# Order of the gate and up matmuls in a fused attention and feed-forward kernel

## The chip, the cores and the metric

The kernel runs on one core of one Trainium2 chip. The metric is the device time of one execution in microseconds, as the median of several runs.

## The reference

The kernel computes a gated cross-attention layer and, on its result, a gated feed-forward with quantized activations and ternary weights. The feed-forward is what the change touches. In `x`, 16 x 256 tokens have 512 features; the hidden width I is 2048.

```python
def bit_linear(x, w):                      # int8-like activations, ternary weights
    qx = activation_quant(x)               # round(x * 127 / rowmax(|x|)), scaled back
    qw = weight_quant(w)                   # round(w / mean|w|) clipped to -1..1, scaled back
    return einsum('bsh,oh->bso', qx, qw)

h = silu(bit_linear(x, w_gate)) * bit_linear(x, w_up)
h = rms_norm(h, ln_weight)
h = bit_linear(h, w_down)
x = x + tanh(g_ffn) * h                    # after: x = x + tanh(g_xattn) * attention(layernorm(x), ctx)
```

## The kernel before

Attention runs first and writes its result to DRAM; then the ternary feed-forward weights are transposed in SBUF, and the feed-forward goes through 32 tiles of 128 tokens. In each tile the gate and the up products (contraction 512, in KD = 4 blocks of 128) are made for 4 blocks c of 512 hidden columns. Gate and up have two PSUM banks each, used in turn. ScalarE makes the SiLU of a gate bank (line 1217), VectorE multiplies it with the up bank (line 1301), GpSimd applies the norm's weight (line 1154), and ScalarE sums the squares (line 1202). Once the tile's four blocks are in, the hidden row is rounded on ScalarE (lines 1194 and 1209), transposed by DMA, and used as the stationary side of 16 down matmuls. TensorE's order in a step is blocks 0, 1, 2 of tile t, the down product of tile t - 2, and block 3 of tile t; every other engine has a fixed order too, which mixes neighbouring tiles.

Of the kernel before, what the change touches and what calls it, by code (L numbers as in the profile page):

```python
# [979 lines left out]
def feed_forward(nc, sh, x1, gate, ln_weight, out):  # L980
# [3 lines left out]
    KD, KI = D // P, I // P  # L984
# [8 lines left out]
    with ExitStack() as ctx:  # L993
# [3 lines left out]
        def sem(name):  # L997
            return ctx.enter_context(nc.semaphore(name))


        wgT = sh.r["o"][:, 0, :].bitcast(BF16).rearrange("p (k n) -> p k n", k=KD)
        wuT = sh.r["o"][:, 1, :].bitcast(BF16).rearrange("p (k n) -> p k n", k=KD)
# [22 lines left out]
        Gp, Up, Yp = ps[0:2], ps[2:4], ps[6]  # L1025
# [8 lines left out]
        g_done, u_done, silu_done, h_done, sq_done, z_done = (sem(n) for n in ("g_done", "u_done", "silu_done", "h_done", "sq_done", "z_done"))  # L1034
# [13 lines left out]
        def wait(e, s, v):  # L1048
            if not isinstance(v, int) or v > 0:
                e.wait_ge(s, v)  # L1050

        def run(e, step):


            step(0, 0, (1, 1, 1, 0, 0))
            step(1, 1, (1, 1, 1, 1, 0))

            step(2, 0)
            step(3, 1)
            with e.Fori(4, TILES - 2, 2) as t:  # L1060
                step(t, 0)
                step(t + 1, 1)
            step(TILES - 2, 0, (0, 1, 1, 1, 1))
            step(TILES - 1, 1, (0, 0, 1, 1, 1))
            step(TILES, 0, (0, 0, 0, 1, 1))
            step(TILES + 1, 1, (0, 0, 0, 0, 1))

        def x_landed(t, i):

            return 8 * t + (16 if i == 0 else 8)  # L1070
# [326 lines left out]
        @block.tensor  # L1397
        def _(pe):
            pe.wait_ge(ident_done, 1)
            for j in range(3):  # L1400
                t_view = sh.tern[j].rearrange("p (t n) -> p t n", t=NROW[j])
                for g in range(GROUP):
                    n = GROUP * j + g
                    if n >= TURN_BANKS:

                        last_in = n - TURN_BANKS
                        pe.wait_ge(wturned_act if last_in % 2 else wturned_dve, last_in // 2 + 1)
                    dst = ps[n % TURN_BANKS][:, :].bitcast(BF16)
                    for a in range(4):
                        for two in range(2):  # L1410
                            if j < 2:
                                src, at = t_view[:, 2 * g + two, a * P:(a + 1) * P], a * 2 + two
                            else:
                                src, at = t_view[:, a, (2 * g + two) * P:(2 * g + two + 1) * P], two * 4 + a
                            last = nc.tensor.transpose(dst[:, at * P:(at + 1) * P], src, ident[:, :])
                    last.then_inc(wturned, 1)

            def gate_up(t, i, c):
                n = NC * t + c
                if c == 0:  # L1420
                    wait(pe, xT_in[i], x_landed(t, i))
                for w, bank, gone, done in ((wgT, Gp, silu_done, g_done), (wuT, Up, h_done, u_done)):
                    wait(pe, gone, n - 1)
                    for k in range(KD):
                        last = nc.tensor.matmul(bank[c % 2][:, :], xT[:, i, k, :], w[:, k, c * CH:(c + 1) * CH], start=(k == 0), stop=(k == KD - 1))  # L1425
                    last.then_inc(done, 1)

            def down(t):
                wait(pe, y_out, t)
                wait(pe, hT_in, 32 * (t + 1))  # L1430
                for k in range(KI):
                    last = nc.tensor.matmul(Yp[:, :], hT[:, k, :], wdT[:, k, :], start=(k == 0), stop=(k == KI - 1))  # L1432
                last.then_inc(y_done, 1)

            pe.wait_ge(wturned_dve, 3 * GROUP // 2)
            pe.wait_ge(wturned_act, 3 * GROUP // 2)

            def step(t, i, has=(1, 1, 1, 1, 1)):
                _, x1_, now, last, last2 = has
                if now:  # L1440
                    gate_up(t, i, 0)
                if now:
                    gate_up(t, i, 1)
                    gate_up(t, i, 2)
                if last2:
                    down(t - 2)
                if now:
                    gate_up(t, i, 3)

            run(pe, step)  # L1450
# [29 lines left out]
```

## Time and profile before

| What | Before |
|---|---|
| Median of 3 runs | 2381.1 us (2379.97 to 2381.68) |
| Profiled execution: its own time | 2378.45 us |
| Its span | 2376.7 us |
| Mean granted TensorE clock | 0.979 |
| Busy, whole span: TensorE matmul, VectorE, ScalarE, GpSimd | 93%, 67%, 54%, 14% |
| 2100 to 2200 us (feed-forward): TensorE matmul, VectorE, ScalarE, GpSimd | 95.14, 82.17, 75.15, 73.32 us of 100 |
| Granted clock in 2100 to 2200 us | 1.00 |
| Gate and up matmuls (line 1425) | 1024 recorded, 239.9 us busy |

The span is the profiled execution as the trace shows it. Busy shares of the whole span average the attention (to about 1950 us) with the feed-forward. Matmuls are pipelined and their recorded durations overlap, so TensorE's pace is read better from the starts of matmuls than from its busy time. Line numbers are those of the kernel above.

### The profile page before, as it was taken

Reading aid. Unit: us, or ns where it says so; the run is one execution under the profiler, and the core shown is the slowest. Engines: PE = TensorE matmul, PEld = TensorE weight load, DVE = VectorE, ACT = ScalarE, POOL = GpSimd, SP = SyncE. Lnnn points to the kernel's source line nnn. Section 1 sums busy time; section 2 is a strip of 40 time slices with the busy share of each in tenths; the row PEclk is TensorE's granted clock in tenths of the full one; section 3 lists DMA queues with packets and bytes.
Section 4 is the critical chain, followed back from the end, with each engine's and each line's share of the span. In section 5 each row is a group of like instructions: output and inputs, shape, how many; then the busy total and the mean of one; then the engine's idle time right before and its main releaser. Section 6 shows DMA issues by size and latency. Waiting matters only on the chain. (4 is left out here: it accounts for less than half of the span.)

```text
span 2376.7 us, 52775 instructions
## 1 busy us (share of the span) xinstructions
PE 2206.3 (93%) x16576; PEld 1507.7 (63%) x16576; DVE 1583.3 (67%) x4000; ACT 1288.0 (54%) x2556; POOL 342.3 (14%) x392
## 2 busy tenths in 40 slices
PE   2279999999999999999999999999999987999997
PEld 1157686767777776768686867676768654333332
DVE  3476575757566666666575766666657477888885
ACT  4445363645444444545363545453536596777775
POOL 0100000000000000000000000000000004777774
PEclk9689999999999999999999999999999998999999
DMA  7210000000000000000100010101000452444443
GB/s 263 99 54 9 28 9 26 9 26 9 26 9 26 18 18 18 18 26 9 35 0 35 0 35 0 35 0 35 0 19 1 178 196 70 102 106 105 102 104 75
DMA packets 129977, 114.84 MB, mean 48 GB/s; under 512 B 87824, under 2 KB 87824, under 8 KB 128784
## 3 DMA queue, kind: packets, MB, share of 16 engines
q1 hardware_dynamic: 129936, 114.32, 16.0%
q8 instruction: 23, 0.38, 0.1%
q14 instruction: 18, 0.15, 0.0%
HBM read 76.55 MB, written 16.78 MB: 39 GB/s over the span
## 5 line engine op out<-in xcount | busy, mean ns | idle before, releaser
L848 PE MATMUL ps<-xcT,w_q 128*128 (+1 forms) x3072 | 378.5, 273 | 19.7 <-DVE w_q L633 19.7
L848 PE MATMUL ps<-xcT,w_k 128*128 (+1 forms) x3072 | 380.9, 274 | 0.0
L862 PE MATMUL ps<-w_v,xcT 128*128 (+1 forms) x1536 | 348.4, 384 | 34.8 <-DVE w_v L633 16.4
L466 ACT ACTIVATE QK<-ps 128x512 f16<-128x512 f32 x256 | 155.1, 606 | 360.0 <-PE ps L848 360.0
L848 PEld LDWEIGHTS ps<-xcT,w_q 128*128 (+1 forms) x3072 | 300.4, 98 | 68.4 <-issue 20.2
L904 PE MATMUL ps<-w_o,VO 128*128 128x512 f16 x1536 | 334.6, 379 | 1.9 <-DVE VO L707 1.9
L848 PEld LDWEIGHTS ps<-xcT,w_k 128*128 (+1 forms) x3072 | 301.8, 98 | 36.4
L453 ACT ACTIVATE Pf<-ps,nb_,bscl 128x256 f32<-128x256 f32 x512 | 286.0, 571 | 30.0 <-DVE nb_ L680 25.9
L862 PEld LDWEIGHTS ps<-w_v,xcT 128*128 (+1 forms) x1536 | 151.5, 99 | 208.6 <-issue 22.4
L461 ACT ACTIVATE PT<-ps 128x1024 f16<-128x1024 f16 x256 | 264.8, 1034 | 29.0 <-PE ps L885 27.5
L612 DVE SCALAR_TENSOR_TENSOR VO<-ps,VO 128x512 f32 (+1 forms) x128 | 88.1, 691 | 277.8 <-ACT VO L397 277.8
L904 PEld LDWEIGHTS ps<-w_o,VO 128*128 128x128 f16 x1536 | 150.2, 98 | 179.2 <-DVE VO L707 2.2
L1425 PE MATMUL fps<-w_o,xT 128*128 128x512 bf16 x1024 | 239.9, 382 | 7.9 <-DMA xT<-xq 1.5
L695 DVE SCALAR_TENSOR_TENSOR Ps<-Pf,rinv,Ps 128x256 f16<-128x256 f32 x512 | 239.0, 507 | 9.1
L874 PE MATMUL ps<-QK 128*128 128x256 f16 x1536 | 211.2, 274 | 32.9 <-DVE QK L701 31.8
L397 ACT ACTIVATE VO<-ps 128x512 f32 (+1 forms) x128 | 76.1, 596 | 292.6 <-PE ps L862 292.6
L893 PE MATMUL ps<-PT,VO 128*128 128x256 f16 x1536 | 209.5, 273 | 2.9 <-ACT PT L461 2.9
L339 POOL TENSOR_TENSOR split<-xraw,split 128x512 f16<-128x512 f32 x32 | 40.7, 1292 | 1151.7 <-ACT split L386 1151.7
L1425 PEld LDWEIGHTS fps<-w_o,xT 128*128 128x128 bf16 x1024 | 93.3, 98 | 149.4 <-DVE hf L1301 28.3
L701 DVE SCALAR_TENSOR_TENSOR QK<-ps,QK 128x512 f16<-128x512 f32 x256 | 175.6, 686 | 13.0 <-ACT QK L466 13.0
L678 DVE TENSOR_REDUCE mx<-ps 128x2 f32<-128x512 f32 x256 | 174.6, 682 | 2.0 <-PE ps L874 1.5
L874 PEld LDWEIGHTS ps<-QK 128*128 128x128 f16 x1536 | 138.3, 98 | 51.4 <-DVE QK L701 38.1
(132 smaller groups left out, 2725.9 us busy)
## 6 DMA issues: line engine op xcount, KB each, us to landing
xraw<-in_x_dram SPq DMA_DIRECT2D x16, 512.0 KB, 3.5
craw<-in_ctx_dram SPq DMA_DIRECT2D x16, 512.0 KB, 3.5
VO<-in_L_xattn_Wo_dram SPq DMA_DIRECT2D x8, 1024.0 KB, 7.2
resid<-in_x_dram SPq DMA_DIRECT2D x16, 512.0 KB, 3.5
x<-resid SPq DMA_DIRECT2D x16, 512.0 KB, 2.8
out_dram<-x1t SPq DMA_DIRECT2D x32, 256.0 KB, 2.4
x1t<-x SPq DMA_DIRECT2D x26, 256.0 KB, 2.9
w_o<-in_L_xattn_Wv_dram SPq DMA_DIRECT2D x4, 1024.0 KB, 11.2
```

Source lines behind the costliest of these rows:

```text
L453: last = nc.scalar.activation(Pf[:, i % 2, t, :], Sp[i % 2][:, t * S:(t + 1) * S], ACT.Exp, bias=nb_[:, i % 2, t:t + 1], scale=bscl[:, 0:1 ...
L461: nc.scalar.activation(PT[:, :, :, :].rearrange("p a t q -> p (a t q)"), PTp16[:, :], ACT.Copy).then_inc(pt_out, 1)
L466: nc.scalar.activation(QK[:, i % 2, HI, :], QKp[i % 2][:, :], ACT.Copy, scale=PROJ_SCALE).then_inc(qk_hi, 1)
L678: nc.vector.tensor_reduce(mx[:, i % 2, :], Sp[i % 2][:, :].rearrange("p (t k) -> p t k", t=NT), AX.X, ALU.max).then_inc(mx_done, 1)
L695: last = nc.vector.scalar_tensor_tensor(Ps[:, i % 2, LO, t, :], Pf[:, i % 2, t, :], rinv[:, i % 2, t:t + 1], Ps[:, i % 2, HI, t, :], ALU.m ...
L701: nc.vector.scalar_tensor_tensor(QK[:, i % 2, LO, :], QKp[i % 2][:, :], PROJ_SCALE, QK[:, i % 2, HI, :], ALU.mult, ALU.subtract).then_inc( ...
L848: last = nc.tensor.matmul(QKp[i % 2][:, side * S:(side + 1) * S], w[:, pw, kt, bass.ds(h * P, P)], xcT[:, bass.ds(par, 1), side, pm, kt, : ...
L862: last = nc.tensor.matmul(MISC[t][:, :], xcT[:, bass.ds(par, 1), 1, pm, kt, t * P:(t + 1) * P].rearrange("p a q -> p (a q)"), w_view["v"][ ...
L874: last = nc.tensor.matmul(Sp[i % 2][:, t * S:(t + 1) * S], QK[:, i % 2, pq, t * P:(t + 1) * P], QK[:, i % 2, pk, S:2 * S], start=((pq, pk) ...
L893: last = nc.tensor.matmul(Op[:, 0:S], V[:, pv, kt, bass.ds(h * P, P)], PT[:, pp, kt, :], start=(kt == 0 and (pv, pp) == PAIRS[0]), stop=(k ...
L904: last = nc.tensor.matmul(MISC[t][:, :], OT[:, h, po, t * P:(t + 1) * P], wo_view[:, pw, h, :], start=(h == 0 and (po, pw) == PAIRS[0]), s ...
L1425: last = nc.tensor.matmul(bank[c % 2][:, :], xT[:, i, k, :], w[:, k, c * CH:(c + 1) * CH], start=(k == 0), stop=(k == KD - 1))
```

## The change

In each block c the eight matmuls are reordered. Before: four gate matmuls (k = 0 to 3), then four up matmuls. After: gate and up alternate for each k, so that both matmuls that take `xT[:, i, k, :]` as their stationary side stand next to each other. Both waits for free banks stand ahead of the first matmul. The semaphores `g_done` and `u_done` are raised by the seventh and the eighth matmul, which write the last part of each bank.

```diff
                 if c == 0:
                     wait(pe, xT_in[i], x_landed(t, i))
-                for w, bank, gone, done in ((wgT, Gp, silu_done, g_done), (wuT, Up, h_done, u_done)):
-                    wait(pe, gone, n - 1)
-                    for k in range(KD):
+                wait(pe, silu_done, n - 1)
+                wait(pe, h_done, n - 1)
+                for k in range(KD):
+                    for w, bank, done in ((wgT, Gp, g_done), (wuT, Up, u_done)):
                         last = nc.tensor.matmul(bank[c % 2][:, :], xT[:, i, k, :], w[:, k, c * CH:(c + 1) * CH], start=(k == 0), stop=(k == KD - 1))
-                    last.then_inc(done, 1)
+                        if k == KD - 1:
+                            last.then_inc(done, 1)
```

## Rows read from the trace of the kernel before

**Rows 1.** Timeline, all engines, one steady tile: start us, us, engine, line, operation.

```profile
2151.39 3.63 PE L1432 MATMUL fps<-VO,hT 128*128 128x512 bf16 x16 [0.35 <-DMA hT<-w_q]
...
2154.85 7.68 PE L1425 MATMUL fps<-w_o,xT 128*128 128x512 bf16 x32
...
2156.75 0.67 ACT L1217 ACTIVATE sg<-fps,xdq 128x512 f32<-128x512 f32 x1
...
2160.68 0.75 DVE L1301 SCALAR_TENSOR_TENSOR hf<-fps,xdq,sg 128x512 f32<-128x512 f32 x1 [0.72 <-ACT sg L1217]
...
2161.49 0.55 PEld L1425 LDWEIGHTS fps<-w_o,xT 128*128 128x128 bf16 x4 [0.40 <-DVE hf L1301]
...
2162.91 3.41 PE L1432 MATMUL fps<-VO,hT 128*128 128x512 bf16 x15 [0.38 <-DMA hT<-w_q]
```

**Rows 2.** Timeline, all engines, the last tile's block 3.

```profile
2350.62 1.89 PE L1425 MATMUL fps<-w_o,xT 128*128 128x512 bf16 x8
...
2351.68 0.69 ACT L1217 ACTIVATE sg<-fps,xdq 128x512 f32<-128x512 f32 x1 [0.72 <-PE fps L1425]
```

## The prediction

> In the steady feed-forward a token tile takes 2162.91 - 2151.39 = 11.52 us from one down product to the next [rows 1]. TensorE isn't quite the limit: sixteen down matmuls take 2154.85 - 2151.39 = 3.46 us, 0.216 us each, so the tile's 48 need 10.4 us, and 1.1 us are waits [rows 1].
>
> The change keeps all matmuls. It moves two moments in each block. The up bank's wait for the product of two blocks earlier now stands ahead of all eight matmuls instead of ahead of the last four; and the gate bank is complete after seven matmuls instead of four. At the end of the kernel, SiLU starts 1.06 us after the first of eight matmuls [rows 2]; three more matmuls make that about 1.71 us.
>
> This closes a ring through ScalarE. Block 3 starts; 1.71 us later its SiLU may start; from there ScalarE's order (integers, square, SiLU of the next tile's block 0) and VectorE's product lead to the release of block 2, 2161.49 - 2156.75 = 4.74 us [rows 1]; block 2 now runs whole behind that release, 1.73 us; the down product takes 3.46 us, and the next block 3 starts. The sum is 11.64 us, and 11.86 us if the first matmul stands 0.22 us behind the released load, my estimate. Before, the ring was 0.65 + 0.87 = 1.52 us shorter and had slack. So a tile takes 0.12 to 0.34 us more; over about 30 steady tiles, with half a microsecond at the end, that is 4 to 11 us.
>
> The strongest way to no slowdown: the waits that already idle TensorE for 1.1 us a tile take the shift up whole, because the 4.74 us shrink when SiLU comes later, and the kernel ends at 2381 us.
>
> In the other direction, a later SiLU could also hold up VectorE's order, which feeds GpSimd, and each tile would lose most of a microsecond.
>
> I predict 2389 us, 8 us more, with a range of 2380.5 to 2404 us. Chances: faster by over 0.2% 0.07, within 0.2% 0.24, slower by over 0.2% 0.69.

## The result, and the profile after

The kernel got slower by four tenths of a per cent.

| What | Before | With the change |
|---|---|---|
| Median of 6 runs each | 2380.43 us (2378.51 to 2381.68) | 2390.07 us (2388.57 to 2393.21) |
| Ratio, 95% interval | | 1.0042 (1.0029 to 1.0054) |
| Profiled execution / its span | 2378.45 / 2376.7 us | 2393.21 / 2391.4 us |
| First down product to the thirtieth, divided by 29 | (2347.17 - 2014.13) / 29 = 11.48 us | (2359.30 - 2018.26) / 29 = 11.76 us |
| Mean granted clock | 0.979 | 0.977 |

The page of the changed kernel has the same number of matmuls and of weight loads, and the busy times hardly move. The first fence is from the page of the kernel before, the second from that of the changed kernel (engine, busy us, share, count; then the gate and up matmuls, now line 1426).

```profile
PE 2206.3 (93%) x16576; PEld 1507.7 (63%) x16576; DVE 1583.3 (67%) x4000; ACT 1288.0 (54%) x2556; POOL 342.3 (14%) x392
...
L1425 PE MATMUL fps<-w_o,xT 128*128 128x512 bf16 x1024 | 239.9, 382 | 7.9 <-DMA xT<-xq 1.5
```

```profile
PE 2202.6 (92%) x16576; PEld 1515.5 (63%) x16576; DVE 1581.9 (66%) x4000; ACT 1295.9 (54%) x2556; POOL 342.6 (14%) x392
...
L1426 PE MATMUL fps<-w_o,xT 128*128 128x512 bf16 x1024 | 237.3, 380 | 35.9 <-DVE hf L1301 33.9
```

Matmul work stayed, idle time grew: these matmuls had 7.9 us of idle time ahead of them before, and have 35.9 us now, 33.9 of them ended by the product on VectorE. The tables of stretches show the same in the steady part (us, then busy us of each engine, granted clock, DMA share, GB/s): TensorE 91.51 of 100 us (second row) where it was 95.14 (first row), at a granted clock of 1.00 in both.

```profile
2100.00:2200.00 100.00, 95.14 (x418) 37.62 (x416) 82.17 (x218) 75.15 (x131) 73.32 (x78) 1.00 0.44 104
```

```profile
2100.00:2200.00 100.00, 91.51 (x414) 39.20 (x413) 80.58 (x217) 75.39 (x125) 72.38 (x78) 1.00 0.42 99
```

Not all of that fall is lost time: with both waits moved ahead alone, an experiment below, TensorE's busy time falls to 92.56 us while a tile takes as long as before. The starts of the matmuls are the measure.

The timeline of one steady tile of the changed kernel answers to [rows 1]. All engines are in it:

```profile
2150.98 5.51 PE L1426 MATMUL fps<-w_o,xT 128*128 128x512 bf16 x24
...
2152.69 0.69 ACT L1217 ACTIVATE sg<-fps,xdq 128x512 f32<-128x512 f32 x1 [0.77 <-PE fps L1426]
...
2153.28 1.99 ACT L1209 ACTIVATE w_q<-w_k 128x1024 bf16<-128x1024 f32 x2
...
2155.17 0.62 ACT L1202 ACTIVATE junk<-hf 128x512 bf16<-128x512 f32 x1
...
2155.78 0.67 ACT L1217 ACTIVATE sg<-fps,xdq 128x512 f32<-128x512 f32 x1
...
2156.64 0.75 DVE L1301 SCALAR_TENSOR_TENSOR hf<-fps,xdq,sg 128x512 f32<-128x512 f32 x1 [1.59 <-PE fps L1426]
...
2157.51 1.42 PEld L1426 LDWEIGHTS fps<-w_o,xT 128*128 128x128 bf16 x8 [1.51 <-issue]
...
2157.54 1.89 PE L1426 MATMUL fps<-w_o,xT 128*128 128x512 bf16 x8 [1.05 <-DVE hf L1301]
...
2159.26 3.62 PE L1434 MATMUL fps<-VO,hT 128*128 128x512 bf16 x16
...
2162.72 3.62 PE L1426 MATMUL fps<-w_o,xT 128*128 128x512 bf16 x16
```

This is a closed ring. Block 3 starts at 2150.98; its SiLU waits for TensorE and starts 1.71 us later; ScalarE then makes the integers, a square and the next tile's SiLU of block 0 without a pause; the product of block 0 follows, and only its end lets block 2 start, 4.85 us after the SiLU of block 3. Block 2 takes 1.72 us, the down product 3.46 us, and the next block 3 starts at 2162.72. The sum is 1.71 + 4.85 + 1.72 + 3.46 = 11.74 us, the tile's time. Before, the down product waited for its transposed input (0.38 us, [rows 1]); that wait is gone here, since TensorE now comes later than the data.

The list of waits between 2000 and 2340 us (us in total, times, longest) says the same, with one trap:

```profile
ACT sg L1217 <- PE fps L1426: 50.9, 59, 1.1
...
DVE hf L1301 <- PE fps L1426: 39.3, 25, 1.6
PE fps L1426 <- DVE hf L1301: 32.0, 30, 2.3
```

The SiLU waits for TensorE 59 times, which in the kernel before it did not do at all in this stretch. The second row should not be believed as it stands. The product at 2156.64 follows the SiLU of 2155.78 by 0.86 us, as it did before the change; that SiLU, not a matmul, came last.

### The profile page after: what moved, and what is told of

It reads as the page before. It is cut to its first block and busy times, and to the rows that moved or that the text cites. A ratio compares the mean times of both kernels' runs of the same rounds, so it can differ in the third digit from the quotient of the medians.

```text
span 2391.4 us, 52896 instructions
## 1 busy us (share of the span) xinstructions
PE 2202.6 (92%) x16576; PEld 1515.5 (63%) x16576; DVE 1581.9 (66%) x4000; ACT 1295.9 (54%) x2556; POOL 342.6 (14%) x392
## 5 line engine op out<-in xcount | busy, mean ns | idle before, releaser
L1426 PE MATMUL fps<-w_o,xT 128*128 128x512 bf16 x1024 | 237.3, 380 | 35.9 <-DVE hf L1301 33.9
L701 DVE SCALAR_TENSOR_TENSOR QK<-ps,QK 128x512 f16<-128x512 f32 x256 | 175.7, 686 | 14.6 <-ACT QK L466 14.6
```

The lines of the kernel that those rows point to most:

```text
L701: nc.vector.scalar_tensor_tensor(QK[:, i % 2, LO, :], QKp[i % 2][:, :], PROJ_SCALE, QK[:, i % 2, HI, :], ALU.mult, ALU.subtract).then_inc( ...
```

## The experiments

The theory: the loss is one ring that needs two things at once, a gate bank that is complete three matmuls later, and a whole block, not half of one, behind the release of the up bank. Rival A says that the early wait alone costs; rival B, that the late SiLU alone costs, whatever the bank waits for; rival C, that alternating banks and weights costs TensorE something itself. All ratios are against the kernel before, run on the same chip beside them.

### Both waits ahead, everything else as before

```diff
-                for w, bank, gone, done in ((wgT, Gp, silu_done, g_done), (wuT, Up, h_done, u_done)):
-                    wait(pe, gone, n - 1)
+                wait(pe, silu_done, n - 1)
+                wait(pe, h_done, n - 1)
+                for w, bank, done in ((wgT, Gp, g_done), (wuT, Up, u_done)):
                     for k in range(KD):
                         ...
                     last.then_inc(done, 1)
```

> Old order of the matmuls (four gate, four up), but both bank waits stand ahead of the eight; the gate bank is still complete after four. Theory (a ring needs both parts: late gate and whole block behind the product's release): the ring is 11.74 - 0.65 = 11.09 us, under the 11.5 us that a tile took before, so nothing changes: 2380 to 2382 us, tile 11.5 us. Rival A (the early wait alone costs, since TensorE stands still longer at each release): tile about 11.75 us, 2388 to 2390 us.

Measured: 2382.32 us against 2379.44 us, ratio 1.0009 (1.0001 to 1.0018). TensorE's timeline:

```profile
2143.10 3.62 PE L1433 MATMUL fps<-VO,hT 128*128 128x512 bf16 x16
2146.56 3.62 PE L1426 MATMUL fps<-w_o,xT 128*128 128x512 bf16 x16
2150.84 1.89 PE L1426 MATMUL fps<-w_o,xT 128*128 128x512 bf16 x8 [0.67 <-DVE hf L1301]
2152.89 1.89 PE L1426 MATMUL fps<-w_o,xT 128*128 128x512 bf16 x8 [0.17 <-DVE hf L1301]
2154.62 3.62 PE L1433 MATMUL fps<-VO,hT 128*128 128x512 bf16 x16
```

The product makes TensorE wait twice a tile here, and yet a tile takes 2154.62 - 2143.10 = 11.52 us, (2350.04 - 2017.31) / 29 = 11.47 us on average. Waits that are seen need not cost, and TensorE's busy time fell without a loss as well:

```profile
2100.00:2200.00 100.00, 92.56 (x417) 39.30 (x416) 82.29 (x215) 78.35 (x135) 73.89 (x78) 1.00 0.44 103
```

The median lies 0.3 us above the range expected. Its 2.9 us are not in the tiles: in the profile the feed-forward, from its first matmul to the end of the span, took 2380.5 - 1992.43 = 388.1 us against 2376.7 - 1989.54 = 387.2 us before. Where they come from stays open. The tile's time is as expected, and rival A falls.

### The gate reported late, everything else as before

```diff
-                for w, bank, gone, done in ((wgT, Gp, silu_done, g_done), (wuT, Up, h_done, u_done)):
+                for w, bank, gone in ((wgT, Gp, silu_done), (wuT, Up, h_done)):
                     wait(pe, gone, n - 1)
                     for k in range(KD):
                         ...
-                    last.then_inc(done, 1)
+                        if bank is Up and k == KD - 2:
+                            last.then_inc(g_done, 1)
+                last.then_inc(u_done, 1)
```

> Old order and old waits, but the gate bank is reported complete only by the seventh matmul (the third of up). Theory: the ring is 1.71 + 4.85 + 0.86 + 3.46 = 10.9 us, under 11.5 us, so the steady tile keeps 11.5 us; only start and end get later, by one to three microseconds: 2381 to 2384 us. Rival B (the later SiLU alone pushes ScalarE's and VectorE's order, whatever the bank waits): tile about 11.75 us, 2388 to 2391 us.

Measured: 2381.98 us against 2379.44 us, ratio 1.0011 (1.0003 to 1.0020). TensorE's timeline:

```profile
2140.82 3.63 PE L1434 MATMUL fps<-VO,hT 128*128 128x512 bf16 x16 [0.38 <-DMA hT<-w_q]
2144.28 7.67 PE L1425 MATMUL fps<-w_o,xT 128*128 128x512 bf16 x32
2152.38 3.63 PE L1434 MATMUL fps<-VO,hT 128*128 128x512 bf16 x16 [0.42 <-DMA hT<-w_q]
```

The picture is that of the kernel before, wait for the transposed input included; the average tile takes (2348.53 - 2015.13) / 29 = 11.50 us. Rival B falls. In the kernel before, the SiLU of block 3 started 2156.75 - 2154.85 = 1.90 us after the block's first matmul [rows 1], since ScalarE was busy until then; a gate that lets it start after 1.71 us holds nothing up. In the profile the feed-forward took 2379.9 - 1990.08 = 389.8 us, 2.7 us more than before: 0.5 us at its start, 0.4 us in the 29 tiles and 1.8 us at its end, about the 2.5 us of the median.

### Both parts, in the old order of the matmuls

The edit is shown against the changed kernel, as are those of the two experiments behind it.

```diff
                 wait(pe, silu_done, n - 1)
                 wait(pe, h_done, n - 1)
-                for k in range(KD):
-                    for w, bank, done in ((wgT, Gp, g_done), (wuT, Up, u_done)):
+                for w, bank in ((wgT, Gp), (wuT, Up)):
+                    for k in range(KD):
                         ...
-                        if k == KD - 1:
-                            last.then_inc(done, 1)
+                        if bank is Up and k == KD - 2:
+                            last.then_inc(g_done, 1)
+                last.then_inc(u_done, 1)
```

> Old order of the matmuls, with both bank waits ahead and the gate reported by the seventh matmul: the change's timing without its alternation. Theory: as the change, tile 11.74 us, 2389 to 2391 us. Rival C (the alternation of the two banks or weight sides costs TensorE something itself): 2381 to 2384 us.

Measured: 2390.96 us against 2379.44 us, ratio 1.0045 (1.0032 to 1.0058). TensorE's timeline:

```profile
2142.24 1.89 PE L1426 MATMUL fps<-w_o,xT 128*128 128x512 bf16 x8 [1.02 <-DVE hf L1301]
2143.96 3.62 PE L1435 MATMUL fps<-VO,hT 128*128 128x512 bf16 x16
2147.41 5.50 PE L1426 MATMUL fps<-w_o,xT 128*128 128x512 bf16 x24
2153.98 1.89 PE L1426 MATMUL fps<-w_o,xT 128*128 128x512 bf16 x8 [1.06 <-DVE hf L1301]
```

A tile takes 2153.98 - 2142.24 = 11.74 us, as in the changed kernel, with four gate matmuls followed by four up matmuls. Rival C falls: the alternation itself neither costs nor saves. Neither part costs a steady tile anything alone, and together they cost all of it.

### The change with four banks for up

```diff
-        Gp, Up, Yp = ps[0:2], ps[2:4], ps[6]
+        Gp, Up, Yp = ps[0:2], ps[2:6], ps[6]
...
-                wait(pe, h_done, n - 1)
+                wait(pe, h_done, n - 3)
```

The matmul and the product index the up banks by c instead of c % 2.

> The change, with four PSUM banks for up instead of two, so that a block waits for the product of four blocks earlier and only for the SiLU of two blocks earlier. Theory: block 2 is released by the SiLU of block 0 instead of its product, about 0.9 us earlier, the ring is about 10.9 us, the tile goes back to 11.5 us and the kernel to 2381 to 2384 us. Rival B and rival C: the tile stays at about 11.75 us, 2388 to 2391 us.

Measured: 2383.17 us against 2379.44 us, ratio 1.0015 (1.0006 to 1.0024). TensorE's timeline:

```profile
2141.14 3.63 PE L1434 MATMUL fps<-VO,hT 128*128 128x512 bf16 x16 [0.46 <-DMA hT<-w_q]
2144.60 5.34 PE L1426 MATMUL fps<-w_o,xT 128*128 128x512 bf16 x24
2150.28 1.90 PE L1426 MATMUL fps<-w_o,xT 128*128 128x512 bf16 x8 [0.34 <-ACT sg L1217]
2152.64 3.63 PE L1434 MATMUL fps<-VO,hT 128*128 128x512 bf16 x16 [0.45 <-DMA hT<-w_q]
```

Block 2 is now released by a SiLU after a pause of 0.34 us instead of by a product after 1.05 us, the down product waits for its DMA again, and the average tile is back at (2348.78 - 2015.47) / 29 = 11.49 us. All the alternation is still in; taking the product out of the ring gave the steady loss back.

### The change with the ring one matmul longer

```diff
+                    order = ((wgT, Gp, g_done), (wuT, Up, u_done))
-                    for w, bank, done in ((wgT, Gp, g_done), (wuT, Up, u_done)):
+                    for w, bank, done in (order[::-1] if k == KD - 1 else order):
```

> The change, with the last two matmuls of each block swapped, so that the gate bank is complete after the eighth matmul and the up bank after the seventh. Theory: the ring gets one matmul longer, 11.74 + 0.22 = 11.96 us, and nothing else moves: 29 steady tiles add 6.3 us to the change, 2396 to 2398 us. If another chain had taken over as the limit of the changed kernel (products on VectorE held up by their up banks or by the order of their queue), a gate later by one matmul would move the tile by less than 0.1 us and the kernel by under 3 us: 2390 to 2393 us.

Measured: 2395.84 us against 2379.14 us, ratio 1.0074 (1.0057 to 1.0091). TensorE's timeline, then a row of its waits between 2000 and 2340 us:

```profile
2109.20 1.89 PE L1427 MATMUL fps<-w_o,xT 128*128 128x512 bf16 x8 [1.27 <-DVE hf L1301]
2110.92 3.62 PE L1435 MATMUL fps<-VO,hT 128*128 128x512 bf16 x16
...
2121.15 1.89 PE L1427 MATMUL fps<-w_o,xT 128*128 128x512 bf16 x8 [1.23 <-DVE hf L1301]
2122.88 3.62 PE L1435 MATMUL fps<-VO,hT 128*128 128x512 bf16 x16
```

```profile
DVE hf L1301 <- ACT sg L1217: 50.3, 30, 1.9
```

A tile takes 2122.88 - 2110.92 = 11.96 us, as the sum of the ring said: one matmul of 0.22 us in the ring is 0.22 us per tile. The median is 0.2 us under the range expected. And the product's wait now bears the name of the SiLU, since the up bank is ready first, which bears out the reading of the misleading row in the changed kernel.

## Why the kernel got slower, and why the forecast held

The cause: the change, alternating gate and up matmuls behind both waits, completes the gate bank after the seventh matmul of a block instead of the fourth, and puts all eight matmuls, instead of four, behind the product that frees the up bank. Together these make a ring through TensorE, ScalarE, VectorE and back that takes 11.74 us, where the kernel before needed 11.48 us a tile on average. 29 such intervals make 29 x (11.76 - 11.48) = 8 us of the measured 9.6 us (2380.4 to 2390.1 us, ratio 1.0042, interval 1.0029 to 1.0054).

**The limit before.** The forecast said that TensorE, with 10.4 us of matmuls in a tile of 11.5 us, was not quite the limit and that the shorter ring had slack. This held. With both waits ahead of the block alone the average tile took 11.47 us, with the late gate alone 11.50 us; each shortened ring stands under a floor of about 11.5 us. What sets that floor was not tested. A chain of VectorE's and GpSimd's fixed orders is a guess, with VectorE busy for 82 of 100 us; it fits that VectorE's reductions waited for GpSimd's results for 27.7 to 30.3 us in total between 2000 and 2340 us in the four kernels at the old pace, and for 14.6 us in the changed one.

**The ring.** Blocks 0 to 3 are the four groups of eight gate and up matmuls of a tile; the down product stands between blocks 2 and 3. The forecast put 1.71 us from the start of block 3 to its SiLU, 4.74 us from there to the release of block 2, 1.73 us for block 2 and 3.46 us for the down product, 11.64 to 11.86 us. The trace shows 1.71, 4.85 (4.82 to the weight load and 0.03 more to the first matmul), 1.72 and 3.46 us, 11.74 us. The upper end rested on an estimate of 0.22 us from the released weight load to the matmul, which was 0.03 us; the lower end took 4.74 us for what was 4.82 us to the load. With both parts of the change put into the old order of the matmuls the tile also took 11.74 us and the kernel 2391.0 us, so the alternation has no cost or gain of its own; with the gate one matmul later still the tile took 11.96 us and the kernel 2395.8 us.

**No slowdown, if the existing waits took up the shift.** The forecast gave a time within 0.2% a chance of 0.24. It named as its reason that the 4.74 us would shrink when the SiLU comes later; they did not shrink but measured 4.82 us. TensorE's waits of 1.1 us a tile were slack under another chain's 11.5 us, and they did not take up the whole shift, as the ring came to 11.74 us. With either half of the change alone it would have come true, with 2382.3 and 2382.0 us against 2379.4 us for the kernel before.

**A larger loss, if the late SiLU held up VectorE's order.** It did not happen. With the late gate alone the steady tile was unchanged, and in the changed kernel VectorE still waits 1.59 us ahead of the product of block 0.

**The step that was mis-sized: the ends.** The forecast gave half a microsecond at the end and nothing at the start. In the two profiled executions the stretch from the thirtieth down product to the end of the span grew from 2376.7 - 2347.17 = 29.5 us to 2391.4 - 2359.30 = 32.1 us, and the stretch from the first feed-forward matmul to the first down product from 24.6 to 25.4 us. Of the 2.6 us, 0.65 us are the later SiLU of the last block (1.71 instead of 1.06 us after its first matmul), and 1.2 us are the last two down products, which ran longer at a lower granted clock. The other 0.7 us lie in the stretch from the start of VectorE's last instruction to the end of the span, which holds the store, and cannot be put down to the change: this stretch took 3.2 us in four of the seven profiles and 3.9 to 4.1 us in the other three, the short time also with the gate one matmul later still (3.18 us), the long one also with the waits ahead alone (4.07 us).

The medians of other kernels speak for longer ends, though not strictly. With the late gate alone start and end grew by 2.3 us together in the profile and the kernel's median by 2.5 us; in the changed kernel with four up banks by 3.2 and 3.7 us; in both, the tiles were nearly as before. But with the waits ahead alone the median grew by 2.9 us too (interval 0.2 to 4.3 us), with start and end only 1.2 us longer, 0.8 us of it in the store. Differences of two or three microseconds between medians are therefore not all explained.

In the two profiles of before and after, the 8.0 us between the first and the thirtieth down product are 6.4 us of the ring (29 x 0.22) and 1.6 us of tiles that ran off the steady time before the change (10.92 us for the first) and less so now (11.58 us). With 0.8 us at the start and 2.6 us at the end the feed-forward got 11.3 us longer there; the medians differ by 9.6 us, with an interval of 7 to 13 us. The forecast of 8 us more, with 0.12 to 0.34 us a tile, came out inside its range because the steady tiles, whose time it had right, are most of the loss. It came out low: beside the ends, it left out the 1.6 us of the tiles that were not steady.

**What the four banks say.** With four PSUM banks for up and the alternation kept, the average tile took 11.49 us and the kernel 2383.2 us against 2379.4 us. The pause of 1.05 us that repeats in each tile of the changed kernel was a shortage of buffers. The Trainium skill, "Perfetto Trace Analysis", section "Optimization Strategy", reads consistent bubbles so: the same gap repeating on the engine that should be saturated "can mean there isn't enough SBUF/PSUM for the next tile to be allocated". The traces agree: with the added banks the pause is 0.34 us and waits for a SiLU. The same page of the Trainium skill, section "Matmul Optimizations", advises that all eight PSUM banks be used; here seven instead of five banks repaired the changed kernel, but made it no faster than the kernel before, whose tile also takes 11.5 us.

## What to carry to other kernels

Before matmuls of two accumulation groups are interleaved, add up the ring: when the first group is complete, what its reader must do, and how much matmul work now stands behind the bank that this reader frees; compare the sum with the present time per tile, not with zero. Two moves that each fit into the slack can cost when made together, so test them apart and together. A wait in the trace is a cost only if its ring is the longest: with both waits moved ahead alone, TensorE waited 0.67 and 0.17 us a tile for the product and the tile took 11.5 us as before.

## What the runs showed of the hardware

**The same stationary side twice in a row saves nothing here.** The count of weight loads stayed at 16576 and the matmuls kept starting 0.216 us apart (3.46 us for sixteen, 1.72 us for eight), in alternating and in plain order.

**A slightly longer pause at the end went with a lower granted clock and slower matmuls.** The last two down products each follow a pause of TensorE. The tables of stretches show them, before first and then with the change: us, TensorE busy, weight loads, VectorE, ScalarE, GpSimd, granted clock, DMA share, GB/s.

```profile
2357.90:2363.50 5.60, 5.58 (x16) 1.98 (x16) 0.00 (x0) 3.49 (x3) 0.00 (x0) 0.63 0.00 0
2368.10:2373.40 5.30, 5.28 (x16) 1.88 (x16) 0.00 (x0) 0.00 (x0) 0.00 (x0) 0.68 0.00 1
```

```profile
2370.80:2376.90 6.10, 6.10 (x16) 2.09 (x16) 0.00 (x0) 3.37 (x3) 0.00 (x0) 0.58 0.00 0
2381.50:2387.40 5.90, 5.90 (x16) 2.00 (x16) 0.00 (x0) 0.00 (x0) 0.00 (x0) 0.60 0.00 0
```

The granted clock, a mix of 1.2 and 2.4 GHz in such a stretch, fell from 0.63 and 0.68 to 0.58 and 0.60, and the two products took 0.5 and 0.6 us more. TensorE had been idle for 5.42 us ahead of the first of them before, and for 6.13 us with the change. The other kernels fall on the same two sides: 5.41 us idle and 5.70 + 5.30 us for the two products with the waits ahead alone; 6.06 us idle and 6.18 + 5.93 us with the late gate alone; 6.05 to 6.29 us idle, and 6.07 to 6.46 us and 5.87 to 6.07 us for the products, in the other three. No run changed this pause alone, so that the pause is the cause is likely but not shown. In the steady tiles, whose pauses are near 1 us, the granted clock stayed at 1.00.

**The start of the feed-forward moves by itself.** Its first matmul stood at 1989.5 us before and at 1992.9 us with the change, though the code up to there is the same; in the other five profiles it lay between 1989.4 and 1992.4 us. The spans of two profiles can therefore differ by a third of the measured 9.6 us for this reason alone (the two above differ by 14.7 us), while the time per tile is a steady measure: in the four kernels at the old pace it lay between 11.47 and 11.50 us.
